# The one-hot of a block of edges: one instruction against sixteen

### Which function is being tuned?

```python
msg_in = jnp.concatenate([x[src], edge_attr], axis=-1)
msg = jax.nn.relu(msg_in @ W_msg + b_msg)
summed = jax.ops.segment_sum(msg, dst, num_segments=n)
counts = jax.ops.segment_sum(jnp.ones((msg.shape[0],), x.dtype), dst, num_segments=n)
mean_msg = summed / jnp.maximum(counts, 1.0)[:, None]
h = jnp.concatenate([x, mean_msg], axis=-1) @ W_upd + b_upd
mu = jnp.mean(h, axis=-1, keepdims=True)
var = jnp.mean(jnp.square(h - mu), axis=-1, keepdims=True)
h = (h - mu) * jax.lax.rsqrt(var + LN_EPS) * gamma + beta
layer = jax.nn.relu(h + x)
result = _layernorm(x + layer, axis=-1)
```

### Which lines change?

The one-hot of a block is made by sixteen `tensor_scalar` instructions, one per tile of 128 x 48, each comparing the row of column numbers with one scalar per partition, instead of by one `tensor_tensor` of 128 x 768 with both operands broadcast. They are issued in fours at the start of each group, and the semaphore counts groups instead of blocks.

```diff
@@ TensorE @@
                 if group == 5:
-                    pe.wait_ge(onehot_ready, 1)
+                    pe.wait_ge(onehot_ready, 2)
...
+                    pe.wait_ge(onehot_ready, group - SUM_LAG + 1)
                     if s == SUM_LAG:
-                        pe.wait_ge(onehot_ready, b + 1)
...
+            pe.wait_ge(onehot_ready, NS)
             for k in range(SUM_LAG):
@@ VectorE @@
-            def make_onehot(b):
-                if b > 1:
-
-                    dve.wait_ge(sums_ready, GROUPS * (b - 1))
-                dve.tensor_tensor(onehot[:, b % 2, :, :],
-                                  iota_f[:, 0:WINDOW].unsqueeze(1).to_broadcast([P, TILES, WINDOW]),
-                                  dst_rel[:, b, :, :].rearrange("p g j -> p (g j)").unsqueeze(2)
-                                  .to_broadcast([P, TILES, WINDOW]), ALU.is_equal).then_inc(onehot_ready, 1)
+            def make_onehot(b, s):
+
+                for j in range(GROUP):
+                    ins = dve.tensor_scalar(onehot[:, b % 2, GROUP * s + j, :], iota_f[:, 0:WINDOW],
+                                            dst_rel[:, b, s, j:j + 1], None, ALU.is_equal)
+                ins.then_inc(onehot_ready, 1)
...
                 at = FIRST_COLUMN[slot_next]
-                make_onehot(b)
                 if ahead:
                     values = load_columns(slot_next, at, DVE_CHUNKS[slot_next][0][0])
                 for s in range(GROUPS):
                     group = GROUPS * b + s
                     slot = group % RING
                     chunks, following = chunks_of(DVE_CHUNKS[slot_next], s)
+                    if b >= 2 and s == 0:
+
+                        dve.wait_ge(sums_ready, GROUPS * (b - 1))
+                    make_onehot(b, s)
                     for k in range(len(chunks) if ahead else 1):
...
-            make_onehot(0)
+            for s in range(GROUPS):
+                make_onehot(0, s)
```

### What did one profiled run look like?

How to read it: one execution, slowest core, us unless ns; L and a number is a source line. 1 busy time by engine, 2 the same in 40 slices (tenths; PEclk the granted TensorE clock), 3 DMA queues, 4 the chain that set the end, 5 groups by cost and what they waited for, 6 DMA issues and landing times.

```text
span 1890.8 us, 53685 instructions
## 1 busy us (share of the span) xinstructions
PE 1588.4 (84%) x9686; PEld 1487.2 (79%) x9686; DVE 1611.1 (85%) x13211; ACT 1676.7 (89%) x14707; POOL 1411.4 (75%) x1478
## 2 busy tenths in 40 slices
PE   5988888888888888988888988888888888888985
PEld 5988787887877787878877877787787877777874
DVE  4379988889888888898888888888888888898885
ACT  0259999999999999999999999999999999999981
POOL 7777777777777777777777777777777777777773
PEclk8986757667677767576667576667667677767576
DMA  9744334344334434334334344344334344334331
GB/s 293 247 155 131 113 126 132 111 129 131 112 127 130 126 114 130 116 123 131 110 127 132 111 129 130 109 129 131 111 129 131 111 128 131 119 120 131 112 128 43
DMA packets 124542, 244.82 MB, mean 129 GB/s; under 512 B 44504, under 2 KB 83730, under 8 KB 110786
## 3 DMA queue, kind: packets, MB, share of 16 engines
q1 hardware_dynamic: 75337, 141.69, 22.5%
q0 software_dynamic: 46944, 96.24, 17.5%
q10 hardware_dynamic: 1921, 3.43, 0.6%
HBM read 228.12 MB, written 13.12 MB: 128 GB/s over the span
## 4 chain that ended last, share of the span: by engine, by line
POOL 72%; issue 23%; PE 2%; DVE 1%; DMA 1%; ACT 0%; POOLq 0%; SPq 0%; DVEq 0%
POOL rows L564 72%; PE banks L639 1%; DMA acc<-xT 1%; DVE acc L838 0%; PE banks L650 0%; PE banks L688 0%; PE banks L665 0%; PE banks L663 0%; DMA rows<-y_rows,src_idx 0%; DMA y_rows<-acc 0%; PE banks L701 0%; DVE most L854 0%; DVE least L852 0%; ACT rows L447 0%; PE banks L702 0%
## 5 line engine op out<-in xcount | busy, mean ns | idle before, releaser
L564 POOL DMA_INDIRECT rows<-y_rows,src_idx x1371 | 1316.9, 961 | 417.7 <-issue 417.7
L462 ACT ACTIVATE acc<-acc 128x4 uint8 x13968 | 1408.1, 190 | 51.0 <-issue 41.4
L1053 DVE COPY acc<-acc 128x4 uint8 x10864 | 889.3, 195 | 53.7 <-issue 51.4
L688 PE MATMUL banks<-acc,msg 128*128 128x48 f32 x3328 | 630.7, 351 | 263.6 <-ACT msg L491 262.3
L688 PEld LDWEIGHTS banks<-acc,msg 128*128 128x128 f32 x3328 | 608.9, 274 | 307.3 <-issue 306.5
L663 PE MATMUL banks<-wm,edge_buf 128*128 128x128 f32 x3328 | 700.8, 366 | 1.0 <-DVE acc L1123 1.0
L663 PEld LDWEIGHTS banks<-wm,edge_buf 128*128 128x128 f32 x3328 | 595.9, 263 | 17.5 <-issue 1.2
L491 ACT ACTIVATE msg<-msg 128x512 f32<-128x512 f32 x416 | 255.9, 615 | 71.6 <-DVE msg L1093 38.1
L1093 DVE TENSOR_TENSOR msg<-banks,rows 128x512 f32<-128x512 f32 x404 | 274.6, 680 | 27.1 <-DMA rows<-y_rows,src_idx 19.9
L692 PE MATMUL banks<-acc,ones 128*32 128x48 bf16 x1664 | 129.9, 204 | 0.0
L665 PE MATMUL banks<-wm,acc 128*128 128x128 f32 x388 | 105.9, 369 | 0.0
(11 more groups left out here) (90 smaller groups left out, 753.8 us busy)
## 6 DMA issues: line engine op xcount, KB each, us to landing
edge_buf<-edgesT SPq DMA_DIRECT2D x104, 1024.0 KB
rows<-y_rows,src_idx POOLq DMA_INDIRECT x1371
acc<-xT SPq DMA_DIRECT2D x25, 256.0 KB, 5.5
y_rows<-acc SPq DMA_DIRECT2D x25, 256.0 KB, 4.8
xT_buf<-xT SPq DMA_DIRECT2D x102, 60.0 KB
x_buf<-x_rows SPq DMA_DIRECT2D x102, 60.0 KB
out<-out_buf SPq DMA_DIRECT2D x102, 60.0 KB
acc<-columns_of_blocks SPq DMA_DIRECT2D x97, 1.0 KB
```

The lines of the kernel that those rows point to most:

```text
L462: ins = act.activation(x_bytes[:, 4 * to:4 * to + 4], x_bytes[:, bass.ds(value - COLUMN_BASE, 4)], ACT.Copy)
L564: pool.indirect_dma_start(into[:, j * F:(j + 1) * F], None, table, bass.IndirectOffsetOnAxis(ap=indices[:, tile:tile + 1].bitcast(U32), ax ...
L688: pe.matmul(seg_places[:, bass.ds(place, WINDOW)], msg[:, s, j * F:(j + 1) * F], onehot[:, half, GROUP * s + j, :], start=False, stop=(j = ...
L1053: ins = dve.tensor_copy(x_bytes[:, 4 * to:4 * to + 4], x_bytes[:, bass.ds(value - COLUMN_BASE, 4)])
```

### How fast was the old version?

| | before |
|---|---|
| median of 3 runs | 1891.35 us |
| profiled execution, time | 1892.62 us |
| its span | 1890.8 us |
| instructions | 53,685 |
| PE busy | 1588.4 us (84%) |
| VectorE (DVE) busy | 1611.1 us (85%), x13211 |
| ScalarE (ACT) busy | 1676.7 us (89%) |
| GpSimd (POOL) busy | 1411.4 us (75%) |
| the chain that ended last | POOL 72%, issue 23% |

### What was predicted before the run?

GpSimd's gathers and a VectorE only some 0.2% faster were taken as both full; 1.0 us a block over 100 blocks, less 20 us of VectorE's waiting, added 80 us: 1970 us, 8 times in 10 within 1920 to 2040 us.

### What happened to the run time?

Change in run time: +9.9%.

The changed kernel took 2079.1 us (median of 4 runs, 2078.14 to 2080.92), the kernel before 1891.57 us beside it: 1.0987 times as long, 95% interval 1.0962 to 1.1012, 187.5 us more. The profiled execution took 2079.84 us with a span of 2078.0 us.

What follows compares the result with a forecast made beforehand.

Steps and rivals of the forecast that it cites:

- VectorE is on the path and what is added comes out at the end: Middle of the kernel: VectorE hardly waits for gathers (3.3 us in all), so time added to it lengthens the run.
- The sixteen instructions: VectorE's one-hot: sixteen take 1.6 to 2.6 us for one of 0.95; block grows 0.7 to 1.7 us, likeliest 1.0.
- the lower pitch: VectorE's compares: 0.20 us per 128-column instruction, about 0.10 us at 48 columns; one scalar should be nearer this.
- The pitches of 0.26 and 0.20 us for 128 columns: VectorE, three back-to-back instructions: 0.86 us with scalar operands or 0.68 us, giving 0.16 or 0.10 us at 48 columns.
- up to 1.24 ns each: VectorE's one-hot: a column costs at most 0.95 us / 768, taken off for 80 columns less.
- The side case of 0.5 us of growth: VectorE's one-hot: if the single-scalar form runs two columns at a time, the block grows by about 0.5 us.
- The register load: VectorE, block start: the first register loads lose their cover under the long instruction, costing up to 0.3 us.
- is full too: VectorE in the middle of the kernel: hardly waits, only some 0.2% faster than GpSimd, whose gathers fill the 17.7 us block.
- the forecast's credit of 20 us for slack: VectorE's waiting, 3.3 us in the middle and 16.1 us from 1840 us on, taken off 100 us.
- The way to not slower: Gathers undisturbed by short instructions run at 945 ns, ending at 1870 us; chances: faster 0.05, within 0.3% 0.07.

### Why was the prediction wrong?

Forecast were 1970 us, with 1920 to 2040 us as range; measured were 2079.1 us. The direction was right, the growth was 187.5 us instead of 80.

**The main cause.** VectorE sets the changed kernel's pace (79% of the chain that ended last), and its block of 16 tiles grew from 17.74 to 19.67 us. The sixteen compares hold it 2.44 us a block where the one instruction held it 0.89 us, and the block's first register load, which the one instruction had covered, now stands bare: 0.91 us. With the sixteen instructions at the old place, ahead of the load, the kernel took 1995.1 us, 100 us over the kernel before beside it. The rest is the move: with the one-hot by groups behind the block's first register load, but made by one instruction a group, it took 1941.9 us, 47 us over. 100 and 47 us are less than 187.5 us because each run took up the same slack of VectorE, some 0.5 us a block or 50 us, which the change as a whole takes up only once (100 + 47 + 50 is 197 us; the one instruction a group cost 0.15 us a block more than one a block, 15 us, which the change doesn't pay on top of its own compares, and 182 us are left, near the 187.5).

**VectorE is on the path and what is added comes out at the end: right.** GpSimd, which had waited for no other engine between 400 and 1800 us, waited 199.5 us for VectorE's adds between 400 and 2000 us.

**The sixteen instructions: inside the bounds, too low as the likeliest.** The prediction put sixteen at 1.6 to 2.6 us and then took 1.0 us of growth a block, since one scalar "should be nearer the lower pitch". They took 2.44 us, 1.55 us more than the one. The pitches of 0.26 and 0.20 us for 128 columns came from instructions with and without a scalar per partition, and the choice between them was the wrong one: with a constant in its place an instruction cost 0.095 us, with the scalar 0.153 us. The columns were also priced wrongly, at up to 1.24 ns each, a price from the two-operand instruction; for the form with a scalar, 24 columns fewer saved 0.010 us, so nearly the whole cost is fixed. With twice as many instructions for the same columns the kernel took 2290.0 us. A high price a column makes the sum come out low here, since it was taken off for the 80 columns that a tile of 48 has less than a tile of 128: at 0.4 ns they save 0.03 us and not 0.10, and the pitch of 0.26 us (of instructions that read two scalars per partition, where the compare reads one) would give 0.23 us and not 0.16. That the upper bound came near the measured 0.153 us is in part luck. The side case of 0.5 us of growth, should the form run two columns at a time, fell as well: that is what it does, by its 0.4 ns a column, and the growth was 1.55 us.

The Trainium skill, page "VectorE: DVE Perf Modes", section "The TRN2 errata — SBUF-src ops pay a fixed extra latency per instruction", gives 58 cycles plus columns over the mode's factor at 0.96 GHz, and says that many small tiles pay the fixed part each. An estimate from it is (58 + 48) / 0.96 = 110 ns for 48 two-operand columns, where 120 ns were measured, and (58 + 24) / 0.96 = 85 ns for 48 columns two at a time, where 95 ns were measured with a constant; with a scalar per partition the measurement is 153 ns. The same page, section "Mode 2×_2P — use both read ports for one tensor", has float32 instructions of one tensor run two columns a cycle; the 0.4 ns a column between 24 and 48 columns of one tensor, against 1.1 ns for two operands (0.63 us less from 768 to 192 columns), agree.

**The register load: the step that failed.** The prediction said that the first register loads lose their cover, "up to 0.3 us", and its sum has no term for it; the 1.0 us a block has room for 0.3 at the most. It is 0.91 us a block: the distance from the last step of the node update to the one-hot went from 0.26 to 1.17 us. With only the first four instructions put ahead of the load the kernel took 2025.9 us, 53 us less. The one long instruction had hidden the load because it was issued ahead of it. So its going gave nothing back: in the kernel before, too, VectorE went on with its copies 1.16 us after the last step of the node update, when the load was done, and all 2.44 us of the sixteen came on top. A diff that moves an instruction past a load moves the load's time too.

**VectorE "is full too", 0.2% faster than GpSimd: wrong, and it hid part of the miss.** Some 0.5 us a block was slack: what is left of a block without the one-hot and the register load is 16.59 us in the kernel before and 16.04 to 16.17 us in the changed kernel and its six variants. The waits that the profile showed, 3.3 us, are a fifteenth of that. In the kernel before the missing time lies in small amounts behind the adds (0.65 us from an add to the next copy, 0.60 in the changed kernel) and ahead of the copies and the node steps, as idle time put down to issue. The trace shows where it comes from. It keeps the moments at which gathers land and at which VectorE's queue passes its wait for them, ahead of the add. In the kernel before, between 600 and 1580 us, the queue passed 81 of 221 such waits within 0.06 us of the landing: it had been held up by the gather. The engine still had copies to do, in the median for 0.5 us, so that no idle time shows at the add, and the register load behind the wait came late. These groups took 0.15 to 0.24 us longer to the next add than others at the same place of a block, some 0.3 us a block; the rest of the 0.5 us is not told apart. In the other seven kernels every gather had landed at least 22 us ahead of the wait. The timeline of before shows such a group; its gather landed at 640.69, and the queue passed the wait at 640.71:

```profile
641.09 0.67 DVE L1093 TENSOR_TENSOR msg<-banks,rows 128x512 f32<-128x512 f32 x1
641.73 1.22 DVE L1053 COPY acc<-acc 128x4 uint8 x12
643.65 0.29 DVE L976 TENSOR_TENSOR xbeta<-x_buf,beta_b 120x128 f32<-120x128 f32 x1 [0.70 <-issue]
```

From the copies to `xbeta` it is 1.92 us there, in median 1.38 us.

Set right, the sum is 1.55 for the compares, 0.91 for the load, less 0.53 of slack: 1.93 us, times 98 blocks 189 us. With the slack right and the two costs as predicted, it would have been 1.0 - 0.5 = 0.5 us a block: the forecast's credit of 20 us for slack was 30 us too small, which the two other misses outweighed.

**The way to not slower** was half right: the long instruction did disturb gathers, which went from 961 to 947 ns once it was gone. But this helps only while GpSimd sets the pace, and in the changed kernel VectorE does.

### What carries over to other kernels?

On VectorE, count instructions before columns: a broadcast two-operand instruction over many tiles beats one instruction with a scalar per tile while the tiles are narrow (by these costs, 0.13 us and 0.4 ns a column against 1.1 ns a column, up to an estimated 190 columns; measured were only tiles of 48), and a scalar per partition has a price of its own. Price a moved instruction with the register load or wait that it had covered. Where two engines run in step, add up distances from start to start for each kind of step in two kernels; idle time put down to issue can be a wait, and the waits that are shown need not be all of the slack.

### What did the hardware show?

- A compare of 128 x 48 float32 held VectorE 0.153 us with a scalar per partition, 0.12 us with a broadcast second operand and 0.095 us with a constant (the last two from one run each); 24 columns instead of 48 saved 0.010 us of the first.
- A register load of VectorE shows no busy time, but behind an emptied engine it held the next instruction up by 0.91 us.
- Gathers that overlap the long two-operand instruction are stretched. In the kernel before, between 600 and 1580 us, the 98 gathers that overlapped it took 1.07 us in the mean and up to 1.71, the other 676 took 0.95 us. The stretch goes with the length of the instruction: over the two-operand one of 192 columns gathers took 0.96 us and up to 1.12, over that of 48 columns 0.95 us and at most 0.99, and over the form with a scalar in the changed kernel 0.94 us, where gathers that overlapped none took 0.95. The timeline shows one beginning inside the long instruction:

```profile
970.34 0.95 DVE L923 TENSOR_TENSOR acc<-iota_f,dst_rel 128x768 f32<-128x768 f32 x1
970.72 1.39 POOL L564 DMA_INDIRECT rows<-y_rows,src_idx  x1 [0.30 <-issue]
```

  The Trainium skill, page "SBUF — State Buffer", section "SBUF: two separate sides", has VectorE's instructions with two SBUF inputs share a port pair with GpSimd instructions that read SBUF, the later one waiting for the whole of the other. The stretch agrees. The section also has instructions in a two-port mode block GpSimd; whether the form with a scalar does so cannot be told here, as the short two-operand instructions showed no stretch either.
- TensorE's granted clock fell from 0.689 to 0.63 of full speed, that is more time at 1.2 GHz of its two levels, while PE's busy share fell from 84 to 81%; its matmuls on the message sums went from 351 to 367 ns. It waited more for ScalarE all the same (249.5 us from 400 to 1800 us, 210.0 in the kernel before), and the chain that ended last has 5% of PE, so this was not what set the time.
